# First two layers' weights loaded over used tokens and keys, and a re-ordered way to the first exponential

## What was changed

Five of the twelve pieces are issued earlier, as soon as tokens and queries that lie under them are used; four are issued with no wait for the key stores, and the last waits are kept for two pieces only (seven follow the last keys' split in all). `CHECKED_AT` is as before. At the start, tokens' projections are scaled in three parts rather than whole, the maximum of the next tokens is taken after the first keys rather than before, the accumulator is cleared first of all, the second block of direct keys (KD 1) is made between the second and the third pair's scores, and ScalarE's share of it comes after the first exponentials. Banks and the number of filler matmuls differ, and a few units of `SETUP_AT` and `VECTOR_AT` move by one to three; their tables are cut here.

```diff
-BANKS_BEFORE = (7, 0, 1, 2, 3, 4, 5, 2, 5, 7)
+BANKS_BEFORE = (7, 0, 1, 2, 5, 7, 3, 2, 4, 5)
 FEW = 4
+HIGH_AFTER = 0
 FIRST_PARTS = ((0, 4), (4, 8), (8, 16))
...
-VECTOR_AT = {0: [(QUANTISED, 1, 0)], 5: [(ROTATE, 1, 0)], 8: [(ROTATE, 1, 1)], 9: [(QUERIES, 0, 0)], 12: [(QUANTISE, 2, 0)],
...
+VECTOR_AT = {0: [(QUANTISED, 1, 0)], 5: [(ROTATE, 1, 0)], 9: [(ROTATE, 1, 1), (QUERIES, 0, 0)], 10: [(QUANTISE, 2, 0)],
...
-DIRECT_AFTER = {8: 3, 5: 2}
+DIRECT_AFTER = {1: 1, 4: 2, 8: 3}
...
-WARMED = {(PR, 0, OWN): 2, (PR, 0, 0): 3, (Q0, 0, OWN): 2, (KD, 0, 0): 4}
+WARMED = {(PR, 0, OWN): 1, (PR, 0, 0): 3, (Q0, 0, OWN): 2, (KD, 0, 0): 8}
...
+        def take_first_keys(v, s, n):
+            c = slice(FIRST_PARTS[n][0] * DK, FIRST_PARTS[n][1] * DK)
+            for t in range(TQ):
+                s.did(v.scalar_tensor_tensor(xq[:, TURN[0] % 2, t, c], bank_of(USE[PR, t // 2, 0])[:, t % 2 * D:][:, c],
+                                             mx[:, 0, 2, t:t + 1], alpha[:, 0, c], ALU.mult, ALU.mult))
+            s.settle()
...
             if use >= 0 and ORDER[use][0] == KD:
                 pe.wait_ge(k_direct, ORDER[use][1] + 1)
+            elif use >= 0 and ORDER[use][0] == XT:
+                pe.wait_ge(qT_saved, TURN[ORDER[use][2]] + 1)
+            elif use >= 0 and ORDER[use][0] == QH:
+                pe.wait_ge(qT_copied, 2)
+            elif use >= 0 and ORDER[use] == (Q0, 0, OWN):
+                pe.wait_ge(few_low, 1)
             elif use >= 0:
                 pe.wait_ge(setup_read, reads(use))
...
-            if kt == 0 and g < 2:
-                pe.wait_ge(setup_read, reads(USE[Q0, g, OWN]))
+            if pair == 0:
+                pe.wait_ge(few_low, 1)
+            if pair == KT:
+                pe.wait_ge(setup_read, reads(USE[Q0, 1, OWN]))
...
             for pair in range(SLOTS):
+                if pair == SLOTS - 1:
+                    setup_pe(pe, *BEFORE[-1])
...
                                ACT.Exp).then_inc(probs_ready, 1)
+                if pair == HIGH_AFTER:
+                    high_parts(act, 1)
                 if pair in DIRECT_AFTER:
                     setup_act(act, KD, DIRECT_AFTER[pair], 0)
...
+        def load_pieces(eng, k, some):
+            for n in some:
+                eng.dma_start(exact_tail["weights"][k][:, 1024 * n:1024 * (n + 1)],
+                              a["mlp"][:, W_AT[k] + 1024 * n:W_AT[k] + 1024 * (n + 1)]).then_inc(fast["w_in"][k], 16)
+        def load_first_layers(pool):
+            pool.wait_ge(x_used, TURN[G - 1] + 1)
+            pool.wait_ge(setup_full, USE[QG, 1, OWN] + 1)
+            load_pieces(pool, 0, (0, 1))
+            load_pieces(pool, 1, (3,))
+            pool.wait_ge(setup_full, USE[PR, 1, G - 1] + 1)
+            load_pieces(pool, 1, (0, 1))
+            store_values(pool, G - 1)
+            pool.wait_ge(setup_read, reads(USE[KT_, 1, G - 1]))
+            load_pieces(pool, 0, (2, 3))
+            load_pieces(pool, 1, (2, 4, 5))
+            for i in range(2):
+                pool.wait_ge(k_out[i], 32 * G)
+            load_pieces(pool, 1, (6, 7))
             pool.wait_ge(low_set, 3)
             pool.memset(KSL[32:64, KSLOTS - 1, 0:D].bitcast(F32), SHIFT).then_inc(shift_rows, 1)
             pool.wait_ge(shift_rows, 1)
-            for g in range(G):
+            for g in range(G - 1):
                 store_values(pool, g)
                 if g + 3 < G:
                     load_x(pool, g + 3)
                 if g == 0:
                     pool.wait_ge(acc_saved, 2)
                     pool.memset(bits[:, :], 0).then_inc(bits_set, 1)
-            pool.wait_ge(setup_read, reads(USE[KT_, 1, G - 1]))
-            for i in range(2):
-                pool.wait_ge(k_out[i], 32 * G)
-            for k in range(2):
-                load_weights(pool, fast, exact_tail, k)
+            load_first_layers(pool)
...
-            pe.wait_ge(consts_in, 16 * 2)
-            pe.matmul(PS[:, 5, 0:P], UTt[:, :], UTt[:, :], start=True, stop=True).then_inc(uut_ready, 1)
             pe.wait_ge(ident_in, 16)
             pe.wait_ge(identb_ready, 1)
-            for step in BEFORE:
+            for step in BEFORE[:-1]:
                 if step == (PR, 0, OWN):
-                    ternary_turn_pe(pe, 0, PS[:, 6, :]).then_inc(signsT_ready, 1)
+                    ternary_turn_pe(pe, 0, PS[:, 5, :]).then_inc(signsT_ready, 1)
+                    pe.wait_ge(consts_in, 16 * 2)
+                    pe.matmul(PS[:, 2, 0:P], UTt[:, :], UTt[:, :], start=True, stop=True).then_inc(uut_ready, 1)
+                if step in WARMED:
+                    bank = PS[:, 3 if step[0] == PR else 0, :]
+                    if step[0] != PR:
+                        pe.wait_ge(few_read, 1)
+                        pe.wait_ge(scaled, 1)
+                    keep_warm(pe, bank, identb[:, :].unsqueeze(1).to_broadcast([P, QW // P, P]), WARMED[step])
+                if step == (PR, 0, OWN):
                     pe.wait_ge(sgn_ready, 1)
-                if step in WARMED:
-                    keep_warm(pe, PS[:, 6, :], identb[:, :].unsqueeze(1).to_broadcast([P, QW // P, P]), WARMED[step])
                 setup_pe(pe, *step)
...
             high_parts(act, 0)
             setup_act(act, Q0, 0, OWN)
             setup_act(act, KD, 0, 0)
-            high_parts(act, 1)
-            setup_act(act, KD, 1, 0)
             attend_act(act)
...
+            v.memset(epsc[:, :], EPS)
+            v.memset(ACC, 0.0).then_inc(acc_saved, 1)
...
             round_tokens(v, OWN)
+            largest(v, s, 0)
             v.wait_ge(signsT_ready, 1)
-            ternary_save_dve(v, 0, PS[:, 6, :])
-            largest(v, s, 0)
+            ternary_save_dve(v, 0, PS[:, 5, :])
             ternary_alpha_dve(v, 0, PS[:, 4, :])
             v.wait_ge(consts_in, 16 * 2)
             v.wait_ge(uut_ready, 1)
-            v.tensor_tensor(gblk[:, :], PS[:, 5, 0:P], mask[:, 0, :], ALU.mult)
-            v.tensor_tensor(gblk0[:, :], PS[:, 5, 0:P], mask[:, 1, :], ALU.mult).then_inc(gblk_ready, 1)
+            v.tensor_tensor(gblk[:, :], PS[:, 2, 0:P], mask[:, 0, :], ALU.mult)
+            v.tensor_tensor(gblk0[:, :], PS[:, 2, 0:P], mask[:, 1, :], ALU.mult).then_inc(gblk_ready, 1)
+            v.wait_ge(gblk_ready, 1)
             round_tokens(v, 0)
             v.wait_ge(qT_saved, 1)
             v.nop().then_inc(setup_read, 1)
...
             v.wait_ge(pool_set, 2)
             wsteps[0].settle()
             rotate_few_queries(v, s)
-            largest(v, s, 1)
+            for i in range(2):
+                v.wait_ge(setup_full, USE[PR, i, 0] + 1)
+            take_first_keys(v, s, 0)
+            rotate_first_keys(v, s, 0)
+            take_first_keys(v, s, 1)
             for n in range(2):
                 v.wait_ge(scaled, n + 1)
                 v.nop().then_inc(setup_read, 1)
             v.wait_ge(qT_saved, 2)
             v.nop().then_inc(setup_read, 1)
-            for i in range(2):
-                setup_dve(v, s, PR, i, 0)
-            rotate_first_keys(v, s, 0)
             low_parts(v, 0)
+            def lower():
+                v.wait_ge(q_high, 1)
+                v.wait_ge(low_set, 3)
+                low_queries(v, 0, bank_of(USE[Q0, 0, OWN]), few_low)
+            rotate_first_keys(v, s, 1, lower)
+            take_first_keys(v, s, 2)
+            for _ in range(2):
+                v.nop().then_inc(setup_read, 1)
             v.wait_ge(qT_copied, 2)
             v.nop().then_inc(setup_read, 1)
-            def lower():
-                v.wait_ge(q_high, 1)
-                v.wait_ge(low_set, 3)
-                low_queries(v, 0, bank_of(USE[Q0, 0, OWN]), setup_read)
-            rotate_first_keys(v, s, 1, lower)
-            v.wait_ge(setup_full, USE[KD, 0, 0] + 1)
-            v.memset(ACC, 0.0).then_inc(acc_saved, 1)
+            v.wait_ge(few_low, 1)
+            v.nop().then_inc(setup_read, 1)
             low_parts(v, 1)
             rotate_first_keys(v, s, 2)
-            v.memset(epsc[:, :], EPS)
+            largest(v, s, 1)
             c = Steps(v, dve_c)
```

More of the change, by code:

```diff
@@ L61 @@
           (KD, 0, 0), (KD, 1, 0)]
-BANKS_BEFORE = (7, 0, 1, 2, 3, 4, 5, 2, 5, 7)
+BANKS_BEFORE = (7, 0, 1, 2, 5, 7, 3, 2, 4, 5)
 FEW = 4
+HIGH_AFTER = 0
 FIRST_PARTS = ((0, 4), (4, 8), (8, 16))
[L65 to L71, removed]
-            100: (FO, 0, 5), 102: (KT_, 0, 7), 106: (KT_, 1, 7), 116: (FO, 0, 6)}
@@ L80 @@
-DIRECT_AFTER = {8: 3, 5: 2}
+SETUP_AT = {0: (KT_, 1, 0), 1: (KD, 2, 0), 2: (KD, 3, 0), 3: (Q0, 1, OWN), 4: (PR, 0, 1), 5: (PR, 1, 1), 6: (KT_, 0, 1),
+            10: (KT_, 1, 1), 12: (QT_, 0, OWN), 15: (QG, 0, OWN), 16: (PR, 0, 2), 17: (PR, 1, 2), 18: (QS, 0, OWN),
+            20: (KT_, 0, 2), 25: (FO, 0, 0), 29: (KT_, 1, 2), 31: (PR, 0, 3), 32: (PR, 1, 3), 33: (FO, 0, 1),
+            36: (KT_, 0, 3), 40: (QT_, 1, OWN), 42: (QG, 1, OWN), 44: (KT_, 1, 3), 46: (QS, 1, OWN), 47: (PR, 0, 4),
```

(29 more changed lines are left out.)

## The program it belongs to

```python
def quant4(x):      # q = clip(round(x / max|x| * 7)) * max|x| / 7, by row
def ternary(w):     # sign(w), 0 where |w| < 0.05 * mean|w|, times the row's mean |w|
proj = quant4(x) @ ternary(Wqkv).T + b          # x: 1 x 4096 x 256, 16 heads of 16
q = proj.reshape(B, N, h, dk).transpose(0, 2, 1, 3)
k = v = proj.reshape(B, h, N, dk)
q, k = rotary(q, N), rotary(k, N)
att = einsum((q @ U), (k @ U)) / sqrt(dk)       # U: 16 x 32
y = softmax(att) @ v
x = layernorm(x + quant4(y) @ ternary(Wo).T)
h = silu(x @ w1.T * s1) * (x @ w2.T * s2)       # 256 -> 1024
h = gelu(h @ h1.T * s)                          # 1024 -> 1024
h = gelu(h @ h2.T * s)
out = layernorm(x + h @ w3.T * s3)              # 1024 -> 256
```

## Where the time went without the edit

| | |
|---|---|
| time, median of 3 runs | 398.08 us (397.0 to 399.13) |
| the profiled execution's own time | 396.97 us |
| its span, slowest core (all: 388.8 to 394.9) | 394.9 us |
| TensorE matmul busy | 351.6 us, 89% |
| ScalarE busy; of it the exponentials (L779) | 278.9 us, 71%; 238.1 us |
| VectorE busy; of it the checks (L825) | 234.4 us, 59%; 22.1 + 8.3 us |
| PEclk, slices 30 to 33 of 40 (286 to 326 us) | 5, 7, 9, 9 |

### One profiled run, no edit

How to read it: one execution, slowest core, us unless ns; L and a number is a source line. 1 busy time by engine, 2 the same in 40 slices (tenths; PEclk the granted TensorE clock), 3 DMA queues, 4 the chain that set the end, 5 groups by cost and what they waited for, 6 DMA issues and landing times.

```text
span 394.9 us, 6146 instructions; the slowest of 8 cores (388.8 to 394.9 us)
## 1 busy us (share of the span) xinstructions
PE 351.6 (89%) x2264; PEld 160.4 (41%) x2264; DVE 234.4 (59%) x535; ACT 278.9 (71%) x331; POOL 23.4 (6%) x48
## 2 busy tenths in 40 slices
PE   2569888999999999999999999999416999999994
PEld 1344322323333223323333233232003788888883
DVE  4686289654696554565693361006679695765446
ACT  2539689899999999999999999999503541211221
POOL 2001000101000001000000000420500000000000
PEclk9978999999999999999999999999957999999999
DMA  7502956949648679358537525799592000000001
GB/s 194 178 3 90 174 100 151 189 153 177 164 111 177 185 153 196 109 125 157 117 107 110 128 65 112 147 314 317 158 316 87 1 2 0 0 2 0 1 5 56
DMA packets 35406, 47.72 MB, mean 121 GB/s; under 512 B 10079, under 2 KB 25774, under 8 KB 35370
## 3 DMA queue, kind: packets, MB, share of 16 engines
q1 hardware_dynamic: 29610, 27.92, 33.8%
q0 software_dynamic: 5088, 18.75, 15.4%
q10 hardware_dynamic: 672, 0.59, 0.6%
HBM read 30.91 MB, written 14.45 MB: 115 GB/s over the span
## 4 chain that ended last, share of the span: by engine, by line
PE 65%; DVE 13%; DMA 10%; issue 5%; ACT 4%; POOL 1%; SPq 1%; DVEq 0%; ACTq 0%; POOLq 0%
PE PS L735 22%; PE PS L727 16%; PE PS L920 15%; DMA h_r<-in_mlp 4%; PE PS L903 4%; DVE bits L825 3%; ACT PB L779 2%; DMA KSD<-khl 2%; DMA qTb<-qb 2%; PE PS L514 2%; PE PS L505 2%; DMA xo<-in_xo 1%; PE PS L556 1%; SPq L668 1%; PE PS L524 1%
## 5 line engine op out<-in xcount | busy, mean ns | idle before, releaser
L779 ACT ACTIVATE PB<-PS 128x1024 f32<-128x1024 f32 x256 | 238.1, 1067 | 7.8 <-PE PS L727 6.8
L735 PE MATMUL PS<-PB,values 128*17 128x512 f32 x1024 | 134.8, 598 | 1.1 <-ACT PB L779 0.9
L727 PE MATMUL PS<-QSL,KSL 49*128 49x512 f32 x512 | 98.9, 457 | 3.9 <-ACT PB L779 3.1
L727 PEld LDWEIGHTS PS<-QSL,KSL 49*128 49x128 f32 x512 | 41.8, 185 | 117.9 <-ACT PB L779 113.7
L968 ACT ACTIVATE hf_r<-PS,s 128x512 f32<-128x512 f32 x16 | 10.8, 689 | 45.9 <-PE PS L920 45.9
L735 PEld LDWEIGHTS PS<-PB,values 128*17 128x17 f32 x1024 | 17.0, 95 | 38.9 <-issue 35.8
L920 PE MATMUL PS<-hidden_b_r,h_r 128*128 128x512 f32 x128 | 29.3, 390 | 0.0
L920 PE MATMUL PS<-hidden_a_r,h_r 128*128 128x512 f32 x128 | 29.2, 389 | 0.0
L608 DVE CAST khl<-PS 128x512 fp32r<-128x512 f32 x15 | 10.4, 691 | 31.6 <-PE PS L514 26.3
L599 DVE SCALAR_TENSOR_TENSOR xq<-PS,mx,alpha 128x256 f32<-128x256 f32 x32 | 13.9, 479 | 22.1 <-PE PS L505 21.9
L825 DVE TENSOR_TENSOR bits<-bits,h_r 128x512 int32<-128x512 int32 x32 | 22.1, 690 | 6.9 <-issue 4.6
(11 more groups left out here) (159 smaller groups left out, 306.2 us busy)
## 6 DMA issues: line engine op xcount, KB each, us to landing
h_r<-in_mlp POOLq DMA_DIRECT2D x16, 512.0 KB, 12.7
KSD<-khl SPq DMA_DIRECT2D x30, 256.0 KB
KSL<-KSD SPq DMA_DIRECT2D x30, 256.0 KB, 5.2
VSD<-values POOLq DMA_DIRECT2D x8, 544.0 KB, 4.2
KSL<-KSD SPq DMA_DIRECT2D x30, 128.0 KB, 5.6
w_r<-in_mlp POOLq DMA_DIRECT2D x6, 512.0 KB, 8.5
xg<-in_x POOLq DMA_DIRECT2D x5, 512.0 KB, 7.3
xg<-in_x SPq DMA_DIRECT2D x3, 512.0 KB, 4.5
```

Of the source, the lines that this page charges most:

```text
L727: ins = pe.matmul(PS[:, 2 * slot + e, :], KSL[r, key_slot, kt % 16 * P:(kt % 16 + 1) * P], QSL[r, g, :], start=True, stop=True, tile_posit ...
L735: ins = pe.matmul(ACC[i * 32:i * 32 + VW, :], V17[:, TQ * g + 2 * e + odd, unit, :], probs[odd][:, e * QW:(e + 1) * QW], start=unit == 0, ...
L779: act.activation(PB[:, pair % RING, :], PS[:, slot:slot + 2, :].rearrange("p a b -> p (a b)"), ACT.Exp).then_inc(probs_ready, 1)
```

## Expected

The prediction took exponentials and matmuls to bound the kernel until 282 us, then TensorE's wait for the vector engine's copy of the sums. Its terms: 398.1 - 10.6 - 0.5 - 0.5 = 386.5 us, range 383.8 to 389.3.

## On the chip

The edit hardly moved the run time (-0.44%).

The changed kernel takes 395.28 us (median of 20 runs) against 397.17 us before (20 runs): ratio 0.9956, 95% interval 0.9939 to 0.9973. It is faster by 0.4%, 1.9 us, where 11.6 us had been forecast (386.5 us against 398.1). The profiled execution took 395.5 us, its slowest core 393.4 us.

The account below looks back on a forecast made before the run.

Parts of the forecast that it names:

- The stop ahead of the last copy of the sums (accS) goes, 10.6 us: End of attention: TensorE's 11.45 us idle before the accS copy goes; copy at 282.1 instead of 292.7 us, 10.6 us saved.
- the checks end near 277 us: End of attention: with weights issued earlier, VectorE's checks need 16.6 us of time free from about 254 to 282.
- Keys come with several us to spare, so I hold it unlikely: Last key groups: keys arrive several us early, so weight pieces sharing DMA engines were held unlikely to starve TensorE.
- early pieces that delay the keys until TensorE starves: Groups 6 and 7: weights delay keys and the start loses more than it gains; about 400 us, chance of slower 0.02.
- The start saves 0.5 us: Kernel start: first exponential perhaps 4 us sooner, most of it handed back; 0.5 us counted as saved.
- handed back as forecast to VectorE's serial work: Start: next tokens' projection waits for a DMA hanging on VectorE, which loses 0.5 us clearing and gains about 1.2 us.
- Up to 1 us more from the clock behind the stop (0.5 us in the sum): Short matmuls ahead of layer one: clock, halved after the idle stretch, stays up; up to 1 us saved.

## Looking back

### Why the prediction was wrong

The prediction was 386.5 us with a range of 383.8 to 389.3, and a chance of 0.02 for a time within 0.5% of the kernel before; measured were 395.28 us against 397.17 before, 0.4% less.

**The main cause.** The new loading trades one stop for another. It takes 10.4 us out from behind the last sums and makes the last sums end 8.9 us later (291.0 instead of 282.1 us in the slowest core of each profile), since five weight pieces are issued at the same moment as the last keys' store and travel on the same DMA engines. In the slowest core the store took 13.2 us to land and the load behind it 9.3; from issue of the store to issue of the load it was 13.8 us, where the slowest core before had 5.6 (246.25 to 251.82, below). Over the cores this time was 5.5 to 7.6 us before and 6.8 to 14.0 after. In three cores the store was as quick as before; there the loads behind it were slow (12 us in the median from issue to landing, where all cores before had 6.5 to 7.9), and TensorE waited 2.3 to 2.7 us all the same. With the five pieces behind the last keys' split held until the keys were stored, and nothing else changed, the kernel took 391.5 us, 3.8 us less than the changed one, and no core waited for the second half of its last keys. With the new loading alone in the old kernel it took 397.99 us, ratio 1.002 (0.999 to 1.0049). From the kernel before, slowest core, TensorE's and SyncE's timelines:

```profile
250.41 0.50 PE L727 MATMUL PS<-QSL,KSL 49*128 49x512 f32 x2 [0.73 <-DMA KSL<-KSD]
...
246.25 1.20 SPq L663 DMA_DIRECT2D KSD<-khl  x2
251.82 1.77 SPq L668 DMA_DIRECT2D KSL<-KSD  x4
```

**The stop ahead of the last copy of the sums (accS) goes, 10.6 us.** Right for the stop: TensorE's wait there fell from 11.45 to 0.90 us, and the time from the last sum to the end from 112.8 to 102.4 us. But the copy was to come at 282.1 us instead of 292.7, which took for granted that the last sums still end at 282; it came at 291.09. Nor did the checks end near 277 us in this core, but at 284.6 (277.3 to 284.8 over the cores): the last two pieces wait for the key store and were issued only at 261.23. They were in time for sums that were themselves late.

**"Keys come with several us to spare, so I hold it unlikely."** This is the step that failed. No row stood behind the slack, and in the sum the pieces appear only as work for VectorE, not as traffic. The kernel before already had a 0.73 us wait for keys at 250.41 us in its slowest core, and waits of 0.65 and 0.85 us near 265 us in two others (cores 1 and 5): there was no slack on either half of the last group's keys. The prediction did name this case, early pieces that delay the keys until TensorE starves, but priced it at about 400 us together with a loss at the start, and gave a slower kernel a chance of 0.02; in the sum it stood at nothing.

**The clock makes the wait dear.** The prediction had no term for the clock behind such waits. In core 0 a wait of 2.66 us for keys ending at 265.05 us was followed by 9 us at a granted clock of 0.50 (the 1.2 GHz level), in which a unit took 3.0 us rather than 1.65. In the slowest core the reported waits for DMA between 220 and 272 us add up to 0.99 + 0.33 + 2.65 + 1.91 = 5.9 us, and the slower units behind the last two of them to 4.2 us (4.7 - 3.1 behind the one at 253.59, 19.6 - 17.0 behind the one at 271.43, to the group's last sum; 3.1 and 17.0 us are what cores at full clock need for the same work). Together that is 10.1 us, about what the last sums lost against the 280.7 us (median core) that the new start reaches with the old loading. With 12 filler matmuls ahead of the wait for the last keys the clock stayed at 1.00 and every core needed 17.0 us for the rest of attention, where the changed kernel's cores needed 17.0 to 20.8. That kernel took 394.0 us, 1.3 us less than the changed one and within the noise of it. The Trainium skill, "TensorE: Matmul & The Clock Gate", section "HAM oscillation — how this bites in real kernels", describes the same pattern: a kernel whose matmuls wait for the next tile's DMA finds the engine throttled when the tile arrives. The trace agrees, with 0.50 after a wait of 2.66 us in core 0, though not every such wait had this effect here: 2.00 and 2.03 us in core 7 did not.

**Which traffic crowds which.** The Trainium skill, "DMA: Bandwidth & Descriptors", section "Queues, rings and completion order", says that each DMA engine takes turns between the queues it has work for, a packet at a time. By that, a key store of 512 KB beside 2.5 MB of weights from another queue is stretched, not just put behind them. The traces agree in part: from issue of the store to issue of the load behind it, core 0 needed 10.3 us and core 4 13.8, but cores 2, 5 and 6 only 6.8 to 7.5, within the 5.5 to 7.6 of the kernel before; there the load was stretched. Whether the time is lost on the engines or in memory, no run here separates.

**The start saves 0.5 us.** Nothing contradicts it, but it is within the noise: with the new start and the old loading the kernel took 396.71 us, ratio 0.9991 (0.9969 to 1.0013), 0.4 us less than the 397.11 of the kernel before. The first exponential came about 4 to 5 us sooner, and by the last sum 0.7 us of it were left at the median core (280.7 against 281.4 us). It was handed back as forecast to VectorE's serial work, partly in a new place: a key transposition one unit earlier waits 1.1 to 2.4 us for the rotated keys, and in four of the eight cores the clock halves behind it.

**Up to 1 us more from the clock behind the stop (0.5 us in the sum).** Missed: the clock did stay up, and nothing came of it. The first transposing matmuls behind the copy took 1.09 us before, at half clock, and 0.63 after, but from their start to the end of the span the slowest core needed 101.4 us before and 101.5 after (101.2 to 102.1 and 101.1 to 101.5 over the cores).

**What is left open.** With the five pieces held until the last keys were stored, 391.5 us still stand 5.0 us above the prediction. In the slowest core of that run the last sum ends at 283.3 us, 2.6 us later than in the median core with the old loading and the new start, and there are small waits beside the pieces that stay early. Behind the last sum it needs 105.7 us instead of 102.4, as the checks, whose weights now come later, end 2.6 us after it and TensorE waits 3.40 us for the copy. No run takes these two apart. Nor is it known why new start and new loading together gain 1.9 us, when the one alone took 396.71 us and the other alone 397.99.

### What to carry to other kernels

When a load is moved into a busy stretch, list what else its queue's neighbours carry there, find the transfer that is needed soonest, and put the longer landing into the sum as a wait. A wait for that transfer in the profile before, however short (0.7 us here), says that its slack is nil. Where the transfer goes out and comes back, either way can be the one that is stretched. On a TensorE-bound stretch count a wait of two or three microseconds again for the half clock that may follow it (0 to 3.8 us here). Issue the bulk load behind the urgent one's completion: 3.8 us came back here for moving one wait up by two lines.

### What the runs showed of the hardware that was not expected

- Short waits on an otherwise busy TensorE came ahead of a fall of the granted clock to 0.50, but their length alone does not tell which ones. In the changed kernel from 230 us on, each of the seven waits for keys of 2.27 to 3.44 us was followed by the half clock, for 9 us behind 2.66 us in core 0 and for 3 us behind 2.27 us in core 6. Below that it went either way: 1.47 us in core 3 and 1.91 us in core 4 brought it, 1.46 us in core 3, 2.00 and 2.03 us in core 7 and 1.17 us in core 1 did not. Near 50 us, where TensorE waited for VectorE, 1.86 us in core 6 brought it, 2.23 and 2.40 us in cores 0 and 7 did not. With 12 filler matmuls in 2.76 us ahead of the wait the clock stayed at 1.00 in all cores.
- The same program lands its traffic differently on its cores: from issue of the last store to issue of the load behind it core 6 took 6.8 us, core 0 10.3 and core 4 13.8 in one execution, and the last sums ended between 283.2 and 291.0 us (279.8 to 282.2 before). Since the slowest core sets the time, the spread counts in full: in the profiled executions the last sum of the slowest core lies at 291.0 us, that of the median core at 286.3; before, 282.2 and 281.4.
